# Experts without padded rows: blocks shared by units of work, and an output written by groups

## What was changed

Experts are no longer padded to whole blocks: the sorted rows are cut into 32 blocks (top 2) or 16 (top 1) without a gap, and a block that holds rows of several experts is worked through once for each. Such a pass is a unit; there are always seven more units than blocks (39 and 23). Each unit multiplies its whole block by its expert's weights, and VectorE adds the result, times a mask of the expert's own rows, to an accumulator in SBUF at the block's place. Every block has its own buffer for gathered rows, so GpSimd issues all gathers first and the scatters behind them; the scatter of block b waits for the sum of unit b + 7. In the top 2 layers the weights of a unit are copied by ScalarE and become the stationary side, so that the hidden tile comes out turned and its two transposes and one copy go. Zeroed padding rows are no longer written. The last layer stores its output from its own block in four groups and leaves out the statistics and the normalization. The diff, cut (the top 1 loop is changed in the same way as the top 2 loop, where its weights were already copied):

```diff
-def most_blocks(choices):
-
-    return (choices * NT * P + E * (P - 1)) // P
+CROSSED = E - 1
+ROWS_X = NT * P
...
-        self.K, self.NB = K, most_blocks(K)
-        NBK, KT = self.NB, K * NT
+        self.K, self.NB, self.unit = K, K * NT, unit
+        self.NU = self.NB + CROSSED
+        NBK, KT, NU = self.NB, K * NT, self.NU
...
-        starts, ends, cum = self.cum[:, 0:E * NT:NT], self.cum[:, NT:E * NT + 1:NT], self.cum[:, 0:E * NT]
         dve.wait_ge(*self.cleared(0))
         dve.wait_ge(*self.counted(0))
         dve.wait_ge(*steps.done(nc.vector.tensor_tensor_scan(self.cum[:, 1:], m.ones_wide[:], ps[:, E * NT:2 * E * NT], 0.0,
                                                              ALU.mult, ALU.add)))
...
         dve.wait_ge(*steps.done(nc.vector.tensor_tensor(self.place[:], ps[:, 0:E * NT].rearrange("p (e t) -> p e t", e=E),
-                                                        self.base[:], ALU.add)))
+                                                        self.cum[:, 0:E * NT].rearrange("p (e t) -> p e t", e=E), ALU.add)))
...
+    def units(self, nc, dve, steps, m):
+
+        NBK, NU, after = self.NB, self.NU, lambda instruction: dve.wait_ge(*steps.done(instruction))
+        ends = self.cum[:, NT:E * NT + 1:NT]
+        last = lambda a, shape: a.unsqueeze(2).to_broadcast(shape)
+        mid = lambda a, shape: a.unsqueeze(1).to_broadcast(shape)
+        after(nc.vector.tensor_tensor(self.past[:], mid(m.multiples[:, 1:NBK + 1], [P, E, NBK]), last(ends, [P, E, NBK]),
+                                      ALU.is_le))
+        after(nc.vector.tensor_reduce(self.full[:], self.past[:], AX.X, ALU.add))
+        after(nc.vector.scalar_tensor_tensor(self.split[:], self.full[:], float(P), ends, ALU.mult, ALU.is_lt))
+        after(nc.vector.tensor_tensor_scan(self.before[:], m.ones_wide[:, 0:E], self.split[:], 0.0, ALU.mult, ALU.add))
+        after(nc.vector.tensor_tensor(self.begin[:], self.full[:], self.before[:], ALU.add))
+        after(nc.vector.tensor_tensor(
+            self.gone[:], mid(self.begin[:, 0:CROSSED], [P, NU, CROSSED]), last(m.counting[:, 0:NU], [P, NU, CROSSED]),
+            ALU.is_le))
+        steps.done(nc.vector.tensor_tensor(self.again[:], self.gone[:], mid(self.split[:, 0:CROSSED], [P, NU, CROSSED]),
+                                           ALU.mult))
+        after(nc.vector.tensor_reduce(self.expert[:], self.gone[:], AX.X, ALU.add))
+        nc.vector.tensor_scalar(self.at[:], self.expert[:], float(self.unit), None, ALU.mult).then_inc(self.at_ready.sem, 1)
+        after(nc.vector.tensor_reduce(self.repeats[:], self.again[:], AX.X, ALU.add))
+        after(nc.vector.tensor_tensor(self.block[:], m.counting[:, 0:NU], self.repeats[:], ALU.subtract))
+        nc.vector.tensor_scalar(self.at_block[:], self.block[:], NBK - 1.0, float(D), ALU.min, ALU.mult)          .then_inc(self.units_ready.sem, 1)
+
+    def masks(self, nc, dve, steps, m):
+
+        NU, after = self.NU, lambda instruction: dve.wait_ge(*steps.done(instruction))
+        ends = self.cum[:, NT:E * NT + 1:NT]
+        steps.done(nc.vector.tensor_scalar(self.end[:], ends, float(NT * P), None, ALU.add))
+        after(nc.vector.scalar_tensor_tensor(self.spot[:], self.repeats[:], -float(P), m.spare_rows[:, 0:NU], ALU.mult, ALU.add))
+        after(nc.vector.tensor_tensor(self.passed[:], self.end[:].unsqueeze(1).to_broadcast([P, NU, E]),
+                                      self.spot[:].unsqueeze(2).to_broadcast([P, NU, E]), ALU.is_le))
+        after(nc.vector.tensor_reduce(self.owner[:], self.passed[:], AX.X, ALU.add))
+        after(nc.vector.tensor_tensor(self.mask[:], self.owner[:], self.expert[:], ALU.is_equal))
...
-        self.xg = [scope.sbuf(f"xg{n}", [P, D]) for n in range(SLOTS)]
-        self.yb = [scope.sbuf(f"yb{n}", [P, D]) for n in range(STORES)]
+        self.xg = scope.sbuf("xg", [P, places.NB, D])
+        self.xT = self.xg
+        self.acc = scope.sbuf("acc", [P, places.NB, D])
...
     def gather(self, pool, b):
         at = bass.IndirectOffsetOnAxis(self.places.index[:, 0, b:b + 1], 0)
         if b >= SLOTS:
-            pool.wait_ge(*self.taken(b - SLOTS))
-        self.nc.gpsimd.indirect_dma_start(self.xg[b % SLOTS][:], None, self.m.rows_x, at)\
+            pool.wait_ge(*self.fetched(b - SLOTS))
+        self.nc.gpsimd.indirect_dma_start(self.xg[:, b, :], None, self.m.rows_x, at)\
             .then_inc(self.m.fetched[b % SLOTS], 16)
 
     def scatter(self, pool, b):
         at = bass.IndirectOffsetOnAxis(self.places.index[:, self.places.K - 1, b:b + 1], 0)
-        pool.wait_ge(*self.y_ready(b))
-        self.nc.gpsimd.indirect_dma_start(self.m.rows_y[0:self.places.K * ROWS_X, :], at, self.yb[b % STORES][:], None)\
+        if b >= STORES:
+            pool.wait_ge(*self.stored(b - STORES))
+        pool.wait_ge(*self.added(min(b + CROSSED, self.places.NU - 1)))
+        self.nc.gpsimd.indirect_dma_start(self.m.rows_y[0:self.places.K * ROWS_X, :], at, self.acc[:, b, :], None)\
             .then_inc(self.m.stored[b % STORES], 16)
 
     def run(self, pool):
-        n = self.places.NB
         pool.wait_ge(*self.places.index_ready(0))
         pool.wait_ge(*self.x_stored(NGROUP - 1, 16))
-        for b in range(min(SLOTS, n)):
+        for b in range(self.places.NB):
             self.gather(pool, b)
-        for b in range(n):
+        for b in range(self.places.NB):
             self.scatter(pool, b)
-            if b + SLOTS < n:
-                self.gather(pool, b + SLOTS)
...
+    def add(self, dve, b, ps_y, y_done):
+
+        acc = self.acc[:].rearrange("p b d -> p (b d)")
+        at = dve.value_load(self.places.at_block[0:1, b:b + 1], min_val=0, max_val=(self.places.NB - 1) * D)
+        dve.wait_ge(*y_done(b))
+        if b:
+            dve.wait_ge(*self.added(b - 1))
+        own = acc[:, bass.ds(at, D)]
+        self.nc.vector.scalar_tensor_tensor(own, ps_y[b % 2][:, 0:D], self.places.mask[:, b:b + 1], own, ALU.mult, ALU.add)\
+            .then_inc(self.added.sem, 1)
...
-            sp.wait_ge(m.constants, 1)
-            spare = m.rows_x[NT * P:, :].rearrange("(b p) d -> p b d", p=P)
-            sp.dma_start(spare, m.XN_behind[:, 0:1, :].to_broadcast([P, most_blocks(2), D])).then_inc(rows_cleared.sem, 16)
-            sp.wait_ge(*rows_cleared(0, 16))
...
+                nc.tensor.transpose(ps_x[b % 2][:, 0:P], exchange.xg[:, b, :], m.ident).then_inc(x_turned.sem, 1)
+
+            tT = exchange.xT[:].rearrange("d b p -> d (b p)")
+            w2 = m.e2_W2[:].rearrange("f e c d -> f (e c d)")
+
+            def up(u):
+                rows = pe.value_load(places.at_block[0:1, u:u + 1], min_val=0, max_val=(NBK - 1) * P)
+                if u < NBK:
+                    pe.wait_ge(*tT_ready(u))
+                if u >= DEPTH:
+                    pe.wait_ge(*hT_ready(u - DEPTH))
+                pe.wait_ge(*w13_ready(u))
+                for c in range(2 * C):
+                    last = nc.tensor.matmul(ps_h[u % DEPTH][:, c * P:(c + 1) * P], w13[u % 2][:, c * P:(c + 1) * P],
+                                            tT[:, bass.ds(rows, P)], start=True, stop=True)
+                last.then_inc(up_done.sem, 1)
+
+            def down(u):
+                expert = pe.value_load(places.at[0:1, u:u + 1], min_val=0, max_val=(E - 1) * F0)
+                pe.wait_ge(*hT_ready(u))
+                if u >= 2:
+                    pe.wait_ge(*exchange.added(u - 2))
                 for c in range(C):
...
+                    last = nc.tensor.matmul(ps_y[u % 2][:, 0:D], hT[u % DEPTH][:, c * P:(c + 1) * P],
+                                            w2[:, bass.ds(expert + c * D, D)], start=c == 0, stop=c == C - 1)
                 last.then_inc(y_done.sem, 1)
 
             pe.wait_ge(*places.at_ready(0))
+            pe.wait_ge(*places.units_ready(0))
             norm_turn(0)
...
+            for u in range(NU + LAG):
+                if u + 1 < NBK:
+                    norm_turn(u + 1)
+                if u < NU:
+                    up(u)
+                if u >= LAG:
+                    down(u - LAG)
...
+            def weights(u):
+                expert = act.value_load(places.at[0:1, u:u + 1], min_val=0, max_val=(E - 1) * F0)
+                if u >= 2:
+                    act.wait_ge(*up_done(u - 2))
+                nc.scalar.copy(w13[u % 2][:], m.e2_W13[:].rearrange("d e f -> d (e f)")[:, bass.ds(expert * 2, 2 * F0)])\
+                  .then_inc(w13_ready.sem, 1)
+
+            act.wait_ge(*places.at_ready(0))
+            weights(0)
             norm(0)
...
+            for u in range(NU):
+                if u + 1 < NBK:
+                    norm(u + 1)
+                if u + 1 < NU:
+                    weights(u + 1)
+                act.wait_ge(*up_done(u))
+                if u >= 2:
+                    act.wait_ge(*hT_ready(u - 2))
```

(179 more changed lines are left out.)

157 lines of the change are left out of this document (54 added, 103 removed).

## The computation

```python
# top 2, F = 256 (behind a latent attention; t is its rms-normalized result)
probs = softmax(t @ router_w)
vals, idx = top_k(probs, 2)
gate = sum(one_hot(idx, E) * (vals / sum(vals))[..., None], axis=1)
hid = silu(einsum('td,edf->tef', t, w1)) * einsum('td,edf->tef', t, w3)
y = einsum('ted,te->td', einsum('tef,efd->ted', hid, w2), gate)

# top 1, F = 512
probs = softmax(xt @ Wr + br)
idx, gates = argmax(probs), max(probs)
xn = (xt - mu) * rsqrt(var + LN_EPS) * ln_g + ln_b
h = relu(einsum('te,td,edf->tf', onehot, xn, W1) + b1[idx])
y = (einsum('te,tf,efd->td', onehot, h, W2) + b2[idx]) * gates
```

## The kernel as it stood

| what | value |
|---|---|
| time, median of three (lowest to highest) | 1788.86 us (1785.36 to 1795.4) |
| the profiled execution: its own time | 1785.33 us |
| its span | 1783.5 us, 32350 instructions |
| granted TensorE clock, mean | 0.854 |
| busy: TensorE, VectorE, ScalarE, GpSimd | 1283.3, 994.2, 817.8, 510.4 us |
| gathers, e_xg<-rows_x, x124 | 0.981 us each on GpSimd, 2.5 us to landing |
| scatters, rows_y<-e_yb, x124 | 0.985 us each on GpSimd |
| 467 to 571 us (first top 2 loop): TensorE, ScalarE, GpSimd busy | 76.64, 31.36, 72.68 of 104 us, granted clock 0.94 |
| in it, mean of one: turn of a hidden tile (L1438), copy e_tT, silu | 0.273, 0.373, 0.385 us |
| clearing write rows_x<-tokens, x1 | 2496 KB, 14.3 us to landing |
| first matmul of the second stage | 24.34 us |

### Profiler output for the unedited kernel

One profiled execution on the slowest core, in us unless ns is written; L12 is line 12 of the kernel. 1 busy time (PEld: TensorE's weight loads), 2 busy tenths in 40 slices (PEclk: granted clock), 3 DMA queues, 4 the chain that ended last, 5 costly groups with the idle time before them and its releaser, 6 DMA issues. The chain is left out here.

```text
span 1783.5 us, 32350 instructions
## 1 busy us (share of the span) xinstructions
PE 1283.3 (72%) x10064; PEld 834.2 (47%) x10064; DVE 994.2 (56%) x3542; ACT 817.8 (46%) x2139; POOL 510.4 (29%) x793
## 2 busy tenths in 40 slices
PE   3999768888477299999995888857715665944394
PEld 2666434445244166666662444434413444922283
DVE  2666556775532476776774766653235855248522
ACT  2455335554232376666661555523225523734264
POOL 1111121111376101111113111127731323724474
PEclk9999959997698699999996899959967866967587
DMA  5000030000111410000000000011120001100012
GB/s 192 12 12 12 21 119 7 6 6 0 43 52 42 139 35 3 3 3 6 3 1 9 8 6 6 3 33 48 48 59 1 2 1 37 52 28 0 24 49 68
DMA packets 54653, 53.59 MB, mean 30 GB/s; under 512 B 7833, under 2 KB 46241, under 8 KB 54561
## 3 DMA queue, kind: packets, MB, share of 16 engines
q1 hardware_dynamic: 46624, 36.18, 6.6%
q0 software_dynamic: 7936, 16.27, 3.1%
HBM read 30.34 MB, written 15.93 MB: 26 GB/s over the span
## 5 line engine op out<-in xcount | busy, mean ns | idle before, releaser
L459 POOL DMA_INDIRECT e_xg<-rows_x,e_p_index x124 | 121.6, 981 | 115.9 <-DVE e_p_index L425 79.4
L1133 ACT ACTIVATE lt_wts<-lt_psum_keys 128x768 f32<-128x768 f32 x128 | 104.2, 814 | 93.7 <-PE lt_psum_keys L972 93.7
L465 POOL DMA_INDIRECT rows_y<-e_yb,e_p_index x124 | 122.1, 985 | 73.6 <-issue 30.2
L1430 PE MATMUL e_psum_bank<-e_W,e_tT 128*128 x156 | 93.1, 680 | 43.6 <-ACT e_tT L1482 41.0
L1532 DVE TENSOR_TENSOR e_hid<-e_silu,e_psum_bank 128x256 f32<-128x256 f32 x78 | 32.9, 421 | 152.2 <-ACT e_silu L1492 152.2
L1248 DVE TENSOR_REDUCE lt_mx<-lt_psum_rows 128x2 f32<-128x256 f32 x136 | 57.3, 421 | 106.2 <-PE lt_psum_rows L972 106.0
L1857 ACT ACTIVATE at_wts<-at_masked,at_nmax 128x128 f32<-128x128 f32 (+1 forms) x256 | 112.7, 449 | 0.4 <-DVE at_nmax L1937 0.4
L1945 DVE COPY at_wtsT<-at_psum_turned 128x384 f32<-128x384 f32 x128 | 65.4, 552 | 69.1 <-PE at_psum_turned L1699 69.1
L1848 ACT ACTIVATE at_sizes<-at_psum_bank 128x384 f32<-128x384 f32 x128 | 55.8, 488 | 91.6 <-PE at_psum_bank L1664 91.2
L1249 DVE TENSOR_REDUCE lt_mx<-lt_psum_rows 128x2 f32<-128x512 f32 x136 | 92.5, 680 | 0.0
L1498 ACT COPY e_yb<-e_psum_bank 128x128 f32<-128x128 f32 x78 | 20.7, 265 | 141.1 <-PE e_psum_bank L1447 141.1
(11 more groups left out here) (443 smaller groups left out, 3603.6 us busy)
## 6 DMA issues: line engine op xcount, KB each, us to landing
e_y<-rows_y SPq DMA_DIRECT2D x24, 256.0 KB, 4.1
lt_xin<-tokens SPq DMA_DIRECT2D x20, 128.0 KB, 2.0
rows_x<-tokens SPq DMA_DIRECT2D x1, 2496.0 KB, 14.3
e_W<-in_L_ffn_w SPq DMA_DIRECT2D x2, 1024.0 KB, 7.2
rows_x<-e_tn SPq DMA_DIRECT2D x8, 256.0 KB, 2.3
e_W<-in_L_ffn_W SPq DMA_DIRECT2D x1, 2048.0 KB
rows_x<-e_xn SPq DMA_DIRECT2D x8, 256.0 KB, 2.3
e_xg<-rows_x,e_p_index POOLq DMA_INDIRECT x124, 2.5
```

Of the source, the lines that this page charges most:

```text
L459: self.nc.gpsimd.indirect_dma_start(self.xg[b % SLOTS][:], None, self.m.rows_x, at)\
L465: self.nc.gpsimd.indirect_dma_start(self.m.rows_y[0:self.places.K * ROWS_X, :], at, self.yb[b % STORES][:], None)\
L1133: nc.scalar.activation(wts[:, n % 4, :, :], key_unit[:, :, 0:3 * P], ACT.Exp, scale=float(DL) ** -0.5).then_inc(key_free.sem, 1)
L1430: nc.tensor.matmul(ps_h[b % 2][:], tT[b % 2][:], w13[:, bass.ds(expert[b] * 2, 2 * F0)], start=True, stop=True)\
```

## Measured

The edit saved 4.0% of the run time.

The changed kernel takes 1715.53 us (median of four, 1712.79 to 1717.31) against 1787.11 us for the kernel before in the same comparison: a ratio of 0.9597, 95% interval 0.9569 to 0.9625, some 72 us. The profiled execution took 1715.27 us with a span of 1713.4 us, where that of before had 1785.33 and 1783.5.

What follows compares the result with a forecast made beforehand. The prediction took GpSimd's gathers and scatters to bound the top 2 stages and TensorE the top 1 stages. Gains of 54 + 6 + 11 + 4 = 75 us gave 1713 us, between 1690 and 1745.

Steps and rivals of the forecast that it cites:

- GpSimd issues a gather and a scatter per block at 2.57 us: Top 2 stages: 39 blocks become 32, 64 issues of 1.28 us take 82 us; 30 us off each stage before coupling.
- GpSimd then ends the stage: Top 2 stages after the change: GpSimd's 82 us of issues outlast TensorE's 63 us and ScalarE's sum, also below 82.
- A unit takes TensorE 1.6 us and ScalarE 1.5 us: Top 2 loop: TensorE needs 63 us for 39 units, ScalarE some 1.5 us a unit, both below GpSimd's 82 us.
- The 3 us that the sum allowed for coupling: Top 2 stages: some 3 us of each stage's 30 us gain lost to coupling, leaving 54 us for both.
- The new unit tables cost 0: Ahead of the expert loops: the unit tables are offset by six steps fewer before the indices, net 0.
- A top 1 stage gains 3 us from seven turns that go: Top 1 stages: TensorE is the limit with 23 units; seven turns and a little of the start go, 6 us for both.
- The end gains 11 us: Last stage: four combines of 1.1 us and a quarter store of some 4 us end the kernel 11 us earlier.
- The start gains 4 us: First stage: the next stage no longer waits behind the clearing write, 4 us.
- Register loads of addresses stall TensorE to 3.2 us a unit: Rival, all four expert stages: some 90 us come back, kernel about 1805 us; slower was given 0.02.

## Review

### Why the prediction was right, and where a step of it missed

The measured cause of the gain is the two top 2 stages: 50.1 of the 70.1 us between the profiled spans. There two engines held nearly the same pace, and the change relieves both: GpSimd took 2.57 us a block for its indirect DMAs, and TensorE 2.50 us for its matmuls and a wait of 0.6 us for the turned tile, as it showed once GpSimd had fewer to issue. In the kernel before, leaving out the gather and the scatter of 7 of 39 blocks gained 7 us, the new arithmetic alone (copied weights as the stationary side, no hidden transposes, the result copied by VectorE and not by ScalarE) 8 us, and both 41 us; the first and the last of these numbers are taken against a control that carries the same added 2 MB copy. That TensorE would hold the old pace alone was not in the forecast, which reckoned with GpSimd's pace and only said that TensorE was busy for most of the time.

- **GpSimd issues a gather and a scatter per block at 2.57 us, 39 blocks become 32, so the 112.3 us from first gather to last scatter fall by 27 us to some 85.** They measured 89.3 us in both stages, 23.0 and 22.0 us less. The issue cost held: 1.25 us a gather, 1.27 a scatter, and no pause within the first 50 of 64 issues. But 39 blocks at 2.57 us are 100 us; the other 12 of the 112.3 lay at the ends, where GpSimd waited 13.8 us for results. The forecast took all of that away, with 64 issues and no wait in 82 us, and put 3 us back. The statement that GpSimd then ends the stage failed: from 523 us on it waited for additions, 11.2 us in all, where the forecast had 3. Against the kernel before its busy time fell by 14.4 us and the gaps of 0.30 us between issues by 6.0 in sum, but its waits by only 2.6. The waits of GpSimd, before (475 to 580 us) and after (462 to 549 us):

```profile
POOL rows_y L465 <- ACT e_yb L1498: 13.8, 5, 4.4
```

```profile
POOL rows_y L475 <- DVE e_acc L506: 11.2, 12, 1.4
```

- **A unit takes TensorE 1.6 us and ScalarE 1.5 us.** This is the term that was mis-sized. Units came every 2.0 us, and from the first up matmul to the last addition the 39 of them took 81.5 us where the sum had 63. That is as long as 64 issues take (82 us), and the units start 5.1 us behind the first gather. TensorE was busy for 46.4 of the 55 us from 480 to 535 us, 1.7 us a unit, and its waits were ended mostly by VectorE's product of the hidden tile; which link of that round sets the 2.0 us was not tested. The waits of TensorE from 470 to 545 us:

```profile
PE e_psum_bank L1448 <- DVE e_hT L1545: 7.3, 23, 0.4
PE e_psum_bank L1448 <- issue: 3.1, 10, 0.4
```

  With 32 units in place of 39 the stretches took 84.7 and 84.2 us, so the seven extra units cost 4.6 and 5.1 us a stage. The 3 us that the sum allowed for coupling were too little.
- **The new unit tables cost 0 against the steps saved before the indices.** In the top 2 stages the balance was better: 2.8 us less from the router's result to the first gather in the first of them, since the masks for 32 blocks are narrower (1.21 for 1.45 us three times over), six steps are gone and three moved behind the indices. The new tables nearly hide there: TensorE's first turn waits for them, 3.5 us behind the start of the first gather where it was 3.0, but its first up matmul comes 5.1 us behind that start where it was 5.0. In the top 1 stages it was worse for the loop. In the last stage the indices come 2.8 us earlier (13.2 and 10.4 us behind the first store of rows), but the biases come 5.96 us behind them where it was 3.23, and TensorE waits for those. The timelines of the last stage, of before and then of after, give the indices, the biases and the first up matmuls:

```profile
1692.38 0.18 DVE L425 CAST e_p_index<-e_p_token 128x23 uint32<-128x23 f32 x1
...
1694.87 0.92 DVE L2626 TENSOR_REDUCE e_b<-e_spread 128x92 f32<-128x736 f32 x1
...
1698.02 2.04 PE L2508 MATMUL e_psum_bank<-e_nT,e_w 128*128 128x128 f32 x8 [0.28 <-issue]
```

```profile
1633.62 0.17 DVE L438 CAST e_p_index<-e_p_token 128x16 uint32<-128x16 f32 x1
...
1638.83 0.92 DVE L2636 TENSOR_REDUCE e_b<-e_spread 128x92 f32<-128x736 f32 x1
...
1641.08 2.07 PE L2528 MATMUL e_psum_bank<-e_xg,e_w 128*128 x8 [0.42 <-ACT e_xg L2576]
```

- **A top 1 stage gains 3 us from seven turns that go.** It gained 0.5 and 1.6 us. TensorE was the limit in both kernels, with the same 0.89 us for four matmuls. A turn was mostly hidden: in the last stage a round with one took 2.46 us and a round without 2.39, so seven of them are worth 0.5 us. With the late biases the first up matmul comes only 1.0 us earlier behind the first store of rows (18.6 and 18.7 us before, 17.6 and 17.7 after), and the way from TensorE's last matmul to the load of the results got 0.7 and 0.8 us longer (2.9 us before, 3.6 and 3.7 after).
- **The end gains 11 us.** It gained 12.5 in the traces. Four combines took 1.14 us each, but the quarter stores ran behind them, and only the last one stood alone: 3.3 us from the end of the last combine to the end of the span.
- **The start gains 4 us.** It gained 4.6: the next stage's load is issued at 19.67 and not at 24.30 us. With both ends put back (the write of zeros, and the statistics, the normalization and the single store at the end) the kernel lost 16 us of 72; the two traces have 17.
- **Register loads of addresses stall TensorE to 3.2 us a unit, about 1805 us: the rival of the forecast.** They were not measured by themselves. In the changed kernel ScalarE and VectorE stood idle for 0.26 and 0.39 us ahead of their instructions with a loaded address; with 2.0 us a unit and not 3.2 that rival is out.

The sum of 75 us stood against 70.1 us in the spans and 72 in the times. It was 9 us too high between the first gathers and the last scatters and 4 us in the top 1 stages, and 5 us too low in the rest of the top 2 stages and 2 us at the two ends of the kernel; that it came so close is in part luck, as 13 us of one sign met 7 us of the other. The unchanged stages moved by 0.8 us in sum, among them the second latent attention, 2.8 us longer at a granted clock of 0.85 for 0.87.

### What to carry to other kernels

Two engines that each work through a block in nearly the same time (2.57 and 2.50 us here) look like one limit: the one without waits. Ask what the other's round would take if the first were free; here each relief alone was worth 7 to 8 us and both 41. A unit that passes through three engines took 2.0 us where its busiest engine worked 1.7, so a sum of one engine's busy time is a lower bound for a new loop. And the order of the tables ahead of a loop counts: in the last stage the indices came 2.8 us earlier, but the biases 2.7 us later behind them, and the first matmul of the loop gained 1.0 us.

### What the runs showed of the hardware

An indirect DMA of 128 rows of 512 bytes kept GpSimd busy for a median of 0.94 us (gather) and 0.97 us (scatter) in the changed kernel, up to 1.46 us for single gathers early in a stage, and the next one started at least 0.30 us later, also where it had nothing to wait for. Its data landed at a median of 2.5 us (gather) and 2.2 us (scatter) from the issue. The Trainium skill, Perfetto Trace Analysis, section "DMA Instruction — SWDGE (GPSIMD)", says that such an instruction's end in the profile is the last descriptor written, not the data moved. The traces here agree: 0.97 us busy against 2.2 us to landing.

The latent attention stages, whose code no kernel here changed, took between 213.7 and 223.1 us in the kernels without the added copy, with a mean granted clock of TensorE between 0.87 and 0.82 of full speed. The view by windows (us, then busy us of TensorE, its weight loads, VectorE, ScalarE, GpSimd, the clock, the DMA share, GB/s), of the second of these stages in the kernel before and in the changed one:

```profile
949.80:1163.50 213.70, 172.38 (x1740) 89.08 (x1740) 139.75 (x505) 107.02 (x194) 37.19 (x101) 0.87 0.02 7
```

```profile
917.80:1134.30 216.50, 175.54 (x1739) 90.31 (x1740) 139.71 (x505) 107.00 (x194) 37.19 (x101) 0.85 0.02 6
```

And of the first one in the changed kernel and in that with 32 units:

```profile
214.20:431.00 216.80, 174.80 (x1739) 89.74 (x1739) 143.11 (x511) 107.11 (x194) 37.68 (x101) 0.86 0.10 31
```

```profile
214.20:437.20 223.00, 181.85 (x1739) 91.41 (x1740) 143.44 (x511) 107.39 (x194) 37.71 (x101) 0.82 0.09 30
```

The instructions are the same to one or two; within each pair the longer stretch is the one with the lower clock. A comparison of a few microseconds in whole times is therefore read from the stretches. And the kernel before with 2 MB more copied from HBM to HBM beside the first of these stages took 7.7 us longer (0.43%, interval 0.26 to 0.61). In its profiled execution that stage was 3.9 us longer, but the second one, with no such copy beside it, was 5.0 us longer too, so how the copy costs time was not found.
